# Window-attention scores on two 64x64 tiles of TensorE, with four masked query copies, an unrolled TensorE loop and contiguous image loads

### What is the reference?

```python
qkv = (xt @ w1.T + b1).reshape(b, ht, wd, c, 3)
qkv = jnp.roll(qkv, (-ws // 2, -ws // 2), axis=(1, 2))       # shifted by two rows and two columns
...
wei = jnp.einsum('bhijpe,bhijqe->bhijpq', Q, K) / scale + pos_emb[rel[..., 0], rel[..., 1]]
# masks on the last row and the last column of windows
out = jnp.einsum('bhijpq,bhijqe->bhijpe', jax.nn.softmax(wei, -1), V) @ w2.T + b2
h = concat([cls_tok, out])
h = h + linear_attention(layernorm(h))
h = h + moe(layernorm(h))
```

### Which lines change?

- The channels of q and k are ordered so that each half of the partitions holds four heads, the high and low parts of each head next to each other. `q_high` writes the high part where the low part belongs and zero elsewhere (`q_m`), and `q_low` takes it from q over all 128 partitions.
- `spread` makes four copies (masked to one head per half) in place of eight, all of them on ScalarE.
- `s` multiplies each window on two 64 x 64 tiles of the array, so 112 matmuls of 64 rows and 64 columns per step replace 56 of 128 and 128.
- The orders of the stages on ScalarE and VectorE change. TensorE and GpSimd run their attention stages without a loop.
- The images are loaded as contiguous rows; two wrapped rows are loaded again behind them, and GpSimd copies the two wrapped columns (`wrap_columns`).

```diff
+    def wrap_columns(n, slot, last):
+        body = img[:, slot, 0:(HT + 2) * WD].rearrange("p (y x) -> p y x", x=WD)
+        after = img[:, slot, WD:(HT + 3) * WD].rearrange("p (y x) -> p y x", x=WD)
+        ny = last - WS // 2
+        nc.gpsimd.tensor_copy(strip[:, 0:ny, :], body[:, WS // 2:last, 0:2]).then_inc(S["strip"], 1)
+        pool.wait_ge(S["strip"], 2 * n + 1)
+        nc.gpsimd.tensor_copy(after[:, WS // 2:last, 0:2], strip[:, 0:ny, :]).then_inc(S["strip"], 1)
...
-    attn_steps([(low_part, 5), (normalise, 4), (shift, 3), (k_low, 2), (take_tokens, 0)], pool.Fori)
+    attn_steps([(low_part, 5), (normalise, 4), (shift, 3), (k_low, 2), (take_tokens, 0)], None)
...
     def q_high(g, u):
         act.wait_ge(S["qk_done"], g + 1)
         if past(g, 1):
-            act.wait_ge(S["qx_dve"], g)
-            act.wait_ge(S["qx_act"], g)
-        nc.scalar.activation(q_s[:, :], ps_q, ACT.Identity, bias=bias_q[:, :]).then_inc(S["q_hi"], 1)
+            act.wait_ge(S["q_lo"], g)
+        nc.scalar.activation(q_m[:, :], ps_q, ACT.Identity, bias=bias_q_low[:, :],
+                             scale=low_rows[:, :]).then_inc(S["q_hi"], 1)
...
-        for h in range(ACT_HEADS):
-            ins = nc.scalar.activation(qx[u % 2][:, :, h, :], q3, ACT.Copy, scale=head_m[:, h:h + 1])
-        ins.then_inc(S["qx_act"], 1)
+        for j in range(HALF):
+            ins = nc.scalar.activation(qx[u % 2][:, :, j, :], q3, ACT.Copy, scale=half_m[:, j:j + 1])
+        ins.then_inc(S["qx_ready"], 1)
...
-    attn_steps([(p_high, 5), (q_high, 2), (k_high, 2), (v_high, 5), (spread, 2), (o_high, 6), (exp, 3)], act.Fori)
+    attn_steps([(q_high, 2), (k_high, 2), (p_high, 5), (v_high, 5), (spread, 2), (o_high, 6), (exp, 3)], act.Fori)
...
-        nc.vector.scalar_tensor_tensor(q_s[C:P, :], ps_q[C:P], bias_q[C:P, :], q_s[C:P, :], ALU.add,
+        if past(g, 1):
+            dve.wait_ge(S["qx_ready"], g)
+        nc.vector.scalar_tensor_tensor(q_s[:, :], ps_q, bias_q[:, :], q_m[:, :], ALU.add,
                                        ALU.subtract).then_inc(S["q_lo"], 1)
-
-    def spread(g, u):
...
-        for h in range(ACT_HEADS, NH):
-            ins = nc.vector.tensor_scalar(qx[u % 2][:, :, h, :], q3, head_m[:, h:h + 1], None, ALU.mult)
-        ins.then_inc(S["qx_dve"], 1)
...
-    attn_steps([(sums, 4), (scores, 3), (reciprocals, 4), (q_low, 2), (maxima, 3), (pairs, 5),
-                (replicate, 4), (spread, 2), (turn, 4), (v_low, 5), (o_low, 6)], dve.Fori)
+    attn_steps([(q_low, 2), (sums, 4), (reciprocals, 4), (replicate, 4), (scores, 3), (maxima, 3), (pairs, 5),
+                (turn, 4), (v_low, 5), (o_low, 6)], dve.Fori)
...
     for w in range(NW):
-        q = qx[u % 2][:, w, :, :].rearrange("p h q -> p (h q)")
         cols = slice(w * WIN, (w + 1) * WIN)
-        nc.tensor.matmul(ps_s[u % 2][:, cols], q, k_h[:, cols], start=True, stop=False)
-        ins = nc.tensor.matmul(ps_s[u % 2][:, cols], q, k_l[:, cols], start=False, stop=True)
+        for k in (k_h, k_l):
+            for rows in (slice(0, C), slice(C, P)):
+                q = qx[u % 2][rows, w, :, :].rearrange("p h q -> p (h q)")
+                ins = nc.tensor.matmul(ps_s[u % 2][rows, cols], q, k[rows, cols], start=k is k_h, stop=k is k_l)
...
-    attn_steps([(qk, 2), (s, 3), (v, 5), (av, 6)], pe.Fori)
+    attn_steps([(qk, 2), (s, 3), (v, 5), (av, 6)], None)
```

More of the change, by code:

```diff
@@ L17 @@
 WIN = WS * WS
+HALF = NH // 2
 WROW = WD // WS
@@ L38 @@
 MASKED = -1e30
+IMG_SLOT = (HT + 3) * WD
 TINY = float(np.finfo(np.float32).tiny)
@@ L57, in swin_linattn_moe @@
         wst = sb("first_consts", [P, first.shape[1]])
-        _, _, _, w2_f, _, bias_q, bias_k, head_m, pair_m, bias_v, b2_bc = \
-            places(wst, [P, P, C, C, E, 1, 1, NH, 2, P, C])
+        _, _, _, w2_f, _, bias_q, bias_k, low_rows, bias_q_low, half_m, pair_m, bias_v, b2_bc = \
+            places(wst, [P, P, C, C, E, 1, 1, 1, 1, HALF, 2, P, C])
         wpk_h = sb("weights_h", [P, 3 * P + E], F16)
@@ L78, in swin_linattn_moe @@
         one_rows = sb("one_rows", [P, P], F16)
-        img = sb("img", [P, 2 * HT, WD])
+        img = sb("img", [P, 2, IMG_SLOT])
+        strip = sb("strip", [P, HT, 2])
         xs = [sb(f"xs{i}", [P, AT], F16) for i in range(4)]
@@ L83, in swin_linattn_moe @@
         k_h, k_l = sb("k_h", [P, AT], F16), sb("k_l", [P, AT], F16)
-        q_s = sb("q_s", [P, AT], F16)
+        q_s, q_m = sb("q_s", [P, AT], F16), sb("q_m", [P, AT], F16)
         spread_buf = sb("spread_buf", [P, 4, NW * P], F16)
-        qx = [spread_buf[:, i, :].rearrange("p (w h q) -> p w h q", h=NH, q=WIN) for i in range(2)]
+        qx = [spread_buf[:, i, 0:NW * C].rearrange("p (w h q) -> p w h q", h=HALF, q=WIN) for i in range(2)]
         sc = [sb(f"sc{i}", [P, AT]) for i in range(2)]
@@ L133, in swin_linattn_moe @@
         flat = img[:, :, :].rearrange("p a b -> p (a b)")
+        FB1 = HT * WD
         w1_f = flat[:, 0:E * HID]
         f2_f = flat[:, E * HID:E * HID + E * NM * C]
-        fb1_f = flat[C:P, HT * WD:HT * WD + E * HID]
-        fb2_f = flat[:, HT * WD + E * HID:HT * WD + E * HID + E * C]
+        fb1_f = flat[C:P, FB1:FB1 + E * HID]
+        fb2_f = flat[:, FB1 + E * HID:FB1 + E * HID + E * C]
         ps = ctx.enter_context(nc.psum_tensor("ps", [P, 8 * 512], F32))
@@ L153, in swin_linattn_moe @@
         ps_y, ps_gate = bank(7)[:, 0:NT * C], bank(6)[:, NT * C:NT * C + NT * E]
-        ACT_HEADS = 5
         def ps_t1(u):
@@ L180, in o_dst @@
             return buf[:, bass.ds(g * AT + ip * AT // 2, AT // 2)].rearrange("p (a j b) -> p j a b", a=WS, b=WS)
-        names = ("consts tables late vx_zero img_top img w_hi split xs_ready xs_lo xrep_ready k_hi k_lo q_hi q_lo qx_dve qx_act "
+        names = ("consts tables late zeroed img_top img0 img1 strip w_hi split xs_ready xs_lo xrep_ready k_hi k_lo q_hi q_lo qx_ready "
                  "qk_done v_done s_done o_done v_hi v_lo sc_ready max_ready shift_ready exp_ready sum_ready rec_ready "
@@ L193, in swin_linattn_moe, with load_rows @@
         block = ctx.enter_context(nc.Block())
-        TOP = 4 * WS
-        def load_rows(eng, b, name, pieces):
-            s = WS // 2
+        TOP = 4 * WS + WS // 2
+        def load_rows(eng, b, slot, name, lo, hi, at):
             for half in range(2):
[L202 to L206, removed]
-        def load_image(eng, b):
[L209 to L215, removed]
+                eng.dma_start(img[C * half:C * half + C, slot, at * WD:(at + hi - lo) * WD],
+                              x[b, :, lo:hi, :].rearrange("c y x -> c (y x)")).then_inc(S[name], 16)
+        def load_image(eng, b):
+            load_rows(eng, b, b % 2, f"img{b % 2}", 0, HT, 0)
+            load_rows(eng, b, b % 2, f"img{b % 2}", 0, WS // 2, HT)
+        IMG = 4 * 16
         def attn_steps(stages, loop):
@@ L225, in step @@
                         fn(s - lag, (u - lag) % 4)
+            if loop is None:
+                for s in range(AB + depth):
+                    step(s, s % 4, True)
+                return
             for s in range(lead):
@@ L241, in _ @@
         def _(sp):
-            load_rows(sp, 0, "img_top", ((0, WS // 2, TOP),))
+            load_rows(sp, 0, 1, "img_top", 0, TOP, 0)
             sp.dma_start(wst[:, :], first).then_inc(S["consts"], 16)
@@ L248, in _ @@
             sp.dma_start(res_t[TAIL:TW, :, :], cls).then_inc(S["late"], 16)
+            sp.wait_ge(S["xs_lo"], 2 * 2)
             load_image(sp, 1)
@@ L395, in _ @@
                 pool.wait_ge(S["zeros"], n + 1)
-            def take_tokens(g, u):
[L399 to L402, removed]
+            def wrap_columns(n, slot, last):
[5 more added lines that the diff above has]
+                nc.gpsimd.tensor_copy(after[:, WS // 2:last, 0:2], strip[:, 0:ny, :]).then_inc(S["strip"], 1)
+                pool.wait_ge(S["strip"], 2 * n + 2)
+            def take_tokens(g, u):
+                b, slot = g // ABB, 1 if g < 2 else g // ABB % 2
+                if g == 0:
+                    pool.wait_ge(S["img_top"], 2 * 16)
+                    wrap_columns(0, slot, TOP)
+                if g == 2 or g >= ABB and g % ABB == 0:
+                    pool.wait_ge(S[f"img{b % 2}"], IMG * (b // 2 + 1))
+                    wrap_columns(b + 1, slot, HT + 2)
                 if past(g, 4):
@@ L406, in rows @@
                 def rows(p0, ip):
-                    return img[p0:P, bass.ds(g % (2 * ABB) * (2 * WS) + ip * WS, WS), :]\
-                        .rearrange("c a (j b) -> c j a b", b=WS)
+                    at = (g % ABB * 2 * WS + ip * WS + WS // 2) * WD + WS // 2
+                    return img[p0:P, slot, at:at + WS * WD].rearrange("c (a j b) -> c j a b", a=WS, b=WS)
                 def dst(p0, ip):
@@ L499, in _ @@
             act.wait_ge(S["consts"], 16)
-            act.wait_ge(S["vx_zero"], 2)
+            act.wait_ge(S["zeroed"], 4)
             act.wait_ge(S["split"], 1)
@@ L617, in _ @@
         def _(dve):
-            for u in range(2):
```

(16 more changed lines are left out.)

### What did one profiled run look like?

How to read it: one execution, slowest core, us unless ns; L and a number is a source line. 1 busy time by engine, 2 the same in 40 slices (tenths; PEclk the granted TensorE clock), 3 DMA queues, 4 the chain that set the end, 5 groups by cost and what they waited for, 6 DMA issues and landing times.

```text
span 760.5 us, 30045 instructions
## 1 busy us (share of the span) xinstructions
PE 582.8 (77%) x10894; PEld 438.2 (58%) x10894; DVE 698.6 (92%) x1925; ACT 554.2 (73%) x1228; POOL 559.7 (74%) x768
## 2 busy tenths in 40 slices
PE   2566666666666556764599999999999999999995
PEld 1355555555555555663366666666666666666664
DVE  4799999999999989996499999999999999999994
ACT  3788888888888754541278887888788878887884
POOL 5766666666666426665178888888888888888887
PEclk9966766656666565555599999999999999999999
DMA  8945009000001300000000000000000000000000
GB/s 118 106 46 46 2 0 84 0 0 0 0 0 44 84 2 1 0 1 0 1 3 16 11 7 11 10 7 7 14 7 7 7 14 7 7 7 14 8 10 12
DMA packets 72008, 13.69 MB, mean 18 GB/s; under 512 B 71129, under 2 KB 71130, under 8 KB 71770
## 3 DMA queue, kind: packets, MB, share of 16 engines
q1 hardware_dynamic: 71962, 13.05, 12.4%
HBM read 9.84 MB, written 3.21 MB: 17 GB/s over the span
## 4 chain that ended last, share of the span: by engine, by line
DVE 35%; POOL 24%; issue 21%; PE 9%; ACT 6%; SPq 2%; POOLq 1%; DVEq 1%; DMA 0%; ACTq 0%
POOL yc L481 11%; POOL acc L487 9%; DVE xrep L655 5%; DVE px L708 4%; DVE ln_n L304 4%; DVE spread_buf L685 3%; DVE o_l L698 2%; DVE hl L857 2%; SPq L205 2%; DVE spread_buf L661 2%; DVE smax L280 2%; POOL xt L314 2%; DVE ssum L666 2%; PE ps L901 2%; ACT hh L604 2%
## 5 line engine op out<-in xcount | busy, mean ns | idle before, releaser
L857 DVE SCALAR_TENSOR_TENSOR hl<-ps,hh 128x512 f16<-128x512 f32 (+1 forms) x400 | 259.3, 668 | 6.0 <-ACT hh L604 2.7
L604 ACT ACTIVATE hh<-ps 128x512 f16<-128x512 f32 (+1 forms) x400 | 232.8, 587 | 37.8 <-PE ps L1042 37.4
L1057 PE MATMUL ps<-f_h,hh 128*128 128x64 f16 x1600 | 181.9, 193 | 18.4 <-DVE hl L857 18.3
L1057 PEld LDWEIGHTS ps<-f_h,hh 128*128 128x128 f16 x1600 | 147.4, 98 | 76.5 <-DVE hl L857 39.1
L1059 PE MATMUL ps<-f_h,hl 128*128 128x64 f16 x1600 | 182.0, 193 | 0.0
L1058 PE MATMUL ps<-f_l,hh 128*128 128x64 f16 x1600 | 181.9, 193 | 0.0
L1058 PEld LDWEIGHTS ps<-f_l,hh 128*128 128x128 f16 x1600 | 143.9, 98 | 19.7
L481 POOL TENSOR_TENSOR yc<-ye,comb 128x256 f32<-128x256 f32 (+1 forms) x200 | 130.3, 652 | 29.0 <-ACT ye L612 11.1
L1041 PE MATMUL ps<-xa,w_h 128*128 128x512 f16 (+1 forms) x400 | 151.0, 377 | 0.0
L1042 PE MATMUL ps<-xb,w_l 128*128 128x512 f16 (+1 forms) x400 | 150.4, 376 | 0.0
L1059 PEld LDWEIGHTS ps<-f_h,hl 128*128 128x128 f16 x1600 | 144.2, 98 | 0.0
(11 more groups left out here) (147 smaller groups left out, 1616.4 us busy)
## 6 DMA issues: line engine op xcount, KB each, us to landing
img<-in_x SPq DMA_DIRECT2D x6, 729.0 KB, 7.6
out_dram<-acc SPq DMA_DIRECT2D x24, 128.0 KB, 1.9
img<-in_x SPq DMA_DIRECT2D x2, 513.0 KB, 7.0
img<-in_f SPq DMA_DIRECT2D x1, 1024.0 KB, 4.9
img<-in_f SPq DMA_DIRECT2D x1, 512.0 KB, 6.8
img<-in_fb SPq DMA_DIRECT2D x1, 512.0 KB, 8.5
img<-in_x SPq DMA_DIRECT2D x2, 216.0 KB, 4.2
img<-in_x SPq DMA_DIRECT2D x14, 27.0 KB, 6.3
```

The lines of the kernel that those rows point to most:

```text
L604: nc.scalar.activation(hh[e % 2][:, m, 0:n], z_src(e, m, n), ACT.Relu).then_inc(S["h_hi"], 1)
L857: nc.vector.scalar_tensor_tensor(hl[e % 2][:, m, 0:n], z_src(e, m, n), 0.0, hh[e % 2][:, m, 0:n], ALU.max, ALU.subtract).then_inc(S["h_lo" ...
L1057: nc.tensor.matmul(dst, hi, f2_h[:, f * NM + m, :], start=False, stop=False, skip_group_check=True)
```

### How fast was the old version?

| what | before |
|---|---|
| time, median of 3 runs (lowest to highest) | 762.07 us (761.86 to 762.37) |
| the profiled execution: span | 760.5 us |
| busy in one step, 180.97 to 190.17 us: VectorE, ScalarE, TensorE, GpSimd | 9.03, 7.63, 6.12, 6.20 of 9.20 us |
| granted TensorE clock in that step | 0.69 |
| VectorE in a step: token copy xrep, scores, maxima, q's second part | 1.45, 0.61, 0.62, 0.69 us |
| ScalarE: one of five spread copies, from start to start | 0.58 us |
| TensorE: first matmul of the v pass (28 pairs) starts at 152.39, its last ends at 154.04 us | 1.65 us |
| in that v pass, distance of two matmuls: the first, the later | 0.03, 0.05 us |

### What happened to the run time?

Slower: a run takes 1.3% more time than it did.

The changed kernel takes 771.97 us (median of 4 runs, 769.52 to 774.06) against 761.97 us before (761.34 to 762.37): ratio 1.013, 95% interval 1.0111 to 1.015. It is slower by 10.0 us.

What follows compares the result with a forecast made beforehand. VectorE was taken to pace the attention loop, with a ring just over its work likeliest after the change: 25 x 0.55, or 14 us, plus 3 us of the start, saved to give 745 us, range 728 to 772 us.

Steps and rivals of the forecast that it cites:

- VectorE set the pace: Attention loop: without three spread copies (0.85 us), VectorE's work fills 8.4 or 8.5 us a step, saving 17 to 20 us.
- The length of the score pass: TensorE, each attention step: 112 smaller matmuls take near 1.7 us if two halves overlap, 3.2 us at 27 ns each.
- the likeliest case: Attention loop: a ring near 8.6 to 8.7 us a step, just over VectorE's work, saving 14 us, plus 3 at the start.
- A ring: Attention, step to step: score pass, v pass, token copy, scores, maxima, shift, low k; 7.0 us plus pass, 8.7 or 10.2.
- a way to a slower kernel: Attention: 112 matmuls do not overlap, step 10.0 us, 25 steps cost 20 us, start returns 3: 779 us; slower 0.28.
- The start: Kernel start: GpSimd's 4.57 us wait for the first image shortens with contiguous rows, less about 1 us for column copies: 3 us.

### Why was the prediction wrong?

The main cause of the measured outcome is the score pass, TensorE's row of score matmuls in each step. On two 64x64 tiles it lasts 2.82 us in the mean, where it lasted 1.62 us on the whole array, and the changed orders put it into a chain that closes on itself from step to step, with nothing to spare. With the pass alone put back on the whole array, and everything else as changed, the kernel took 730.5 us, 41.5 less than the changed kernel and 31.8 less than the one before in the same comparison. (That run measures the time alone: its weights are the 64 columns of a window and the 64 behind them, since four copies do not fill 128 columns with the eight heads.) With the tiles kept and half of their matmuls left out it took 732.7 us.

- The prediction let VectorE set the pace, and without its three spread copies a step was to last 8.4 to 8.5 us, worth 17 to 20 us: right in kind, and too small. (The 8.4 us are the old step less the copies; from VectorE's busy 9.03 us they leave 8.2.) With the pass on the whole array VectorE was busy 98% and the step 7.91 us; with the old places of the high part's copy (ScalarE) and of the token copy (VectorE) put back, and the tiles kept, 98% and 8.30 us. The changed kernel never reached this bound: its step was 9.28 us and VectorE idled in it.
- The length of the score pass was left between 1.7 us, if the two tiles overlap, and 3.2 us, if each of the 112 matmuls costs the 27 ns of one of the 56; "about 1.7 us" went into the likeliest case. This is the step that failed. The two matmuls of a pair do start within 4 to 7 ns of each other, but at the half clock (0.50) a pair takes 53 ns, twice the 27 ns of the one matmul on the whole array that it replaces, and the pass 3.16 us: nothing is saved. At the full clock (1.00) it takes 31 ns against 25, and the pass 1.94 us. The pass ran at the half clock most of the time.
- A ring, a chain that closes on itself from step to step, of seven microseconds plus the pass was put through the v pass, the token copy and the maxima. With a pass of 2.82 us that gives 9.8 us, but the token copy took 0.63 us in place of the 1.45 in that sum, so about 9.0, an estimate. The ring that closed was another, and longer: score pass 2.87, two k copies 1.05, high part of the probabilities 0.71, then GpSimd's low part 1.40, normalise 0.91, shift 1.05 and low part of k 1.28, in sum 9.27 us, the step. It came from ScalarE's new order, which puts the copy of the high part behind the k copies, and those wait for the score pass; the prediction read VectorE's new order and passed over ScalarE's. With that copy first again, alone, the kernel took 759.8 us, 12.2 less.
- The token copy's new place did matter: with it alone put back behind the pairs the kernel took 757.6 us, 14.3 less. In part it did so in a way not foreseen, by running against the low part of the probabilities (1.44 us beside it, 1.04 apart). With both orders put back and the tiles kept it took 747.2 us, 15.0 below the kernel before in the same comparison.
- The prediction also named a way to a slower kernel: tiles that do not overlap, a step of 10.0 us and 779 us. It had the place and the sign, and at the half clock its price of the pass held. It missed by size: an ordinary step was 9.28 us, and of the 10.7 us that the 27 steps lost, 7.2 lie in three long ones that no term held.
- The start was to bring 3 us, because GpSimd no longer waits 4.57 us for the first image. That wait did go, but the first score pass did not hang on it: it started at 18.08 us, 0.2 earlier, and as it lasts 3.16 us the first scores came 1.3 us later. With the pass on the whole array they came at 19.78 us, 0.2 before the old kernel's.

The Trainium skill, in "TensorEngine Tiling (Array Packing)", § Restrictions, says that column tiling disables Fast Weight Load. The traces agree in sign: at the half clock the record of a load of 64 columns on a tile lasts 153 ns, that of a load of 128 columns on the whole array 104 ns. That the loads are why a pair is slow is not shown, since no run here separates the weight load from the matmul. The same page, § Key Properties, says that different tiles can load weights and multiply in parallel. The starts of the pairs agree with it; their pace does so at the full clock (31 ns, less than twice 25), and at the half clock no time is saved (53 ns, twice 27).

Not settled are the gaps of TensorE inside its passes (3.56, 2.62 and 1.38 us), of which two stand behind image loads. That its instructions came late is argued from the instruction queue's 1.00 MB against 0.51, and from such gaps standing in every kernel with straight TensorE code and not in the one before. With TensorE's stages in a loop (0.59 MB) two of the three long steps went, another came, and the time did not fall (773.8 us). With the pass on the whole array, in straight code too, gaps of 1.63 and 0.77 us stand in another pass and lengthen no step; this fits gaps that cost time only where their pass has no slack, but it is not shown.

### What carries over to other kernels?

Before matmuls of few columns are split over tiles of the array, price the pair of tiles against the one full-array matmul that it replaces, at the half clock too: here the pair cost twice as much at the half clock, and a quarter more at the full one. When stages change places in an engine's list, follow for each moved stage what the stage now ahead of it waits for, on every engine: a copy that needed nothing from the score pass was put behind one that did, and a whole engine's list came with it. An engine that is relieved gains nothing as long as such a ring is longer than its work; sum the ring link by link from the timelines, not from the releasers that the profile names.

### What did the runs show of the hardware?

The full-array pass of 56 matmuls of 16 columns hardly depends on the granted clock: 1.55 us at 1.00, 1.64 at 0.50. On two tiles it does: a pair takes 31 ns at 1.00 and 53 ns at 0.50, and passes without a gap ranged from 1.94 to 3.16 us. At the start of the kernel, where the profile prints 1.00 before any change of the clock is on record (the first, at 49 us, is one to 1.00), matmuls keep the pace that they have at 0.50 later (53 ns a pair, 27 ns on the whole array).

VectorE's and GpSimd's operations lengthen each other, by as much as a factor of two, and which of them is lengthened goes by which starts first. The same token copy took 0.63 us where it started with or ahead of GpSimd's low part of the probabilities, which then took 1.44 us in place of 1.04. It took 1.45 us where GpSimd's low part of k had started 0.21 us before it, as in the kernel before, from VectorE's and GpSimd's timelines:

```profile
184.55 1.45 DVE L655 COPY xrep<-xs 128x1792 f16<-128x1792 f16 x1
...
184.34 1.18 POOL L436 TENSOR_TENSOR k_l<-hh,k_h 128x448 f16<-128x448 f32 x1
```

One of the two pair operations took 0.45 us where a GpSimd operation started 0.16 us after it, and 1.14 us where one had started 0.20 us before it; the means ran from 0.79 to 1.04 us. So a VectorE that is 98% busy can still be made faster by moving a stage, here one of ScalarE's: 8.58 to 8.30 us a step, with the pair operations at 0.79 us in place of 0.92. The Trainium skill, in "SBUF — State Buffer", § SBUF: two separate sides, says that the two engines share a pair of ports under an exclusive lock, and that the loser fully blocks. The traces agree: the copy that started behind GpSimd's operation ended 0.48 us after it, and the low part that started behind the copy lost 0.4 us.
